# Sixteen column loads of TensorE moved among the singles' products, and weight splits begun one unit sooner

**Trace summary.** How to read it: one execution, slowest core, us unless ns; L and a number is a source line. 1 busy time by engine, 2 the same in 40 slices (tenths; PEclk the granted TensorE clock), 3 DMA queues, 4 the chain that set the end, 5 groups by cost and what they waited for, 6 DMA issues and landing times.

```text
span 146.6 us, 3524 instructions
## 1 busy us (share of the span) xinstructions
PE 142.9 (97%) x942; PEld 133.9 (91%) x942; DVE 111.8 (76%) x267; ACT 96.4 (66%) x208; POOL 67.6 (46%) x112
## 2 busy tenths in 40 slices
PE   7899999999999999999999999999999999999994
PEld 7898887788878999989999999999999999999993
DVE  4798977898577665886786788998798556678784
ACT  3424875445569588777779849879876491975551
POOL 6533986750001258755268746675872457000000
DMA  5970000003998778787357866626999960001213
GB/s 135 318 267 4 2 0 2 0 0 104 315 310 250 248 201 288 239 287 248 92 224 241 249 165 247 217 74 197 312 329 354 358 258 0 4 20 56 72 56 90
DMA packets 16547, 25.04 MB, mean 171 GB/s; under 512 B 1552, under 2 KB 12048, under 8 KB 16528
## 3 DMA queue, kind: packets, MB, share of 16 engines
q1 hardware_dynamic: 16096, 24.68, 51.9%
q10 hardware_dynamic: 432, 0.14, 0.4%
HBM read 19.97 MB, written 1.05 MB: 143 GB/s over the span
## 4 chain that ended last, share of the span: by engine, by line
PE 94%; DMA 3%; SPq 1%; issue 0%; DVE 0%
PE gu L552 15%; PE gu L553 14%; PE gu L554 14%; PE yy L552 8%; PE yy L553 8%; PE yy L554 8%; PE gu L721 7%; PE gu L829 5%; PE yy L766 3%; DMA w<-w0c_dram 3%; PE yy L789 3%; PE yy L864 2%; PE yy L582 2%; PE gu L568 2%; PE gu L766 1%
## 5 line engine op out<-in xcount | busy, mean ns | idle before, releaser
L521 POOL TENSOR_TENSOR split_lo<-raw,split_hi 128x512 fp32r<-128x512 f32 x20 | 25.9, 1293 | 36.3 <-ACT split_hi L958 36.3
L552 PE MATMUL gu<-xd,split_hi 128*128 128x384 f32 (+1 forms) x80 | 25.7, 321 | 0.4 <-issue 0.3
L1333 DVE TENSOR_TENSOR yy<-gelu_s,gu 128x384 f32<-128x384 f32 (+1 forms) x32 | 19.0, 594 | 8.5 <-ACT gelu_s L968 4.9
L553 PE MATMUL gu<-xd,split_hi 128*128 128x384 f32 (+1 forms) x80 | 25.1, 314 | 0.0
L554 PE MATMUL gu<-xd,split_lo 128*128 128x384 f32 (+1 forms) x80 | 25.1, 314 | 0.0
L968 ACT ACTIVATE gelu_s<-gu 128x384 f32<-128x384 f32 (+1 forms) x38 | 20.1, 529 | 6.3 <-PE gu L721 3.3
L984 ACT ACTIVATE prod_hi<-yy 128x384 fp32r<-128x384 f32 (+1 forms) x32 | 16.6, 518 | 11.2 <-DVE yy L1333 10.6
L1338 DVE TENSOR_TENSOR prod_lo<-yy,prod_hi 128x384 fp32r<-128x384 f32 (+1 forms) x32 | 18.9, 589 | 2.4 <-issue 0.7
L914 ACT ACTIVATE gelu_s<-gu 128x512 f32<-128x512 f32 x16 | 9.6, 599 | 13.0 <-PE gu L554 10.3
L528 POOL TENSOR_TENSOR dn_lo<-raw,dn_hi 128x256 fp32r<-128x256 f32 x20 | 14.8, 750 | 4.5 <-ACT dn_hi L976 4.5
L552 PEld LDWEIGHTS gu<-xd,split_hi 128*128 128x128 f32 x80 | 15.1, 188 | 1.4 <-issue 0.9
(11 more groups left out here) (215 smaller groups left out, 335.3 us busy)
## 6 DMA issues: line engine op xcount, KB each, us to landing
raw<-skw_dram SPq DMA_DIRECT2D x16, 768.0 KB, 4.6
xd<-x_hl SPq DMA_DIRECT2D x26, 128.0 KB, 3.3
w<-w_dram SPq DMA_DIRECT2D x6, 386.5 KB, 4.3
raw<-w_dram SPq DMA_DIRECT2D x6, 386.5 KB, 4.5
xT<-xT_dram SPq DMA_DIRECT2D x4, 256.0 KB, 4.7
outT_dram<-x3T SPq DMA_DIRECT2D x15, 64.0 KB, 1.7
xs<-xT SPq DMA_DIRECT2D x6, 64.0 KB, 3.6
w<-w0c_dram SPq DMA_DIRECT2D x1, 256.0 KB, 4.1
```

Of the source, the lines that this page charges most:

```text
L521: pool.tensor_tensor(split_lo[:, t % SPLIT_SLOTS, :], raw[:, i % RAW_SLOTS, h * I:(h + 1) * I], split_hi[:, t % SPLIT_SLOTS, :].bitcast(F3 ...
L552: pe.matmul(out, w_hi, m_hi, start=start, stop=False)
L553: pe.matmul(out, w_hi, m_lo, start=False, stop=False)
L1333: dve.tensor_tensor(out, gelu_s[:, u % 2, 0:n], gu[:, 2 + u % 2, 0:n], ALU.mult).then_inc(ex_prod_done, 1)
```

**Starting point.**

| | before |
|---|---|
| median of 3 runs | 148.44 us (147.59 to 148.55) |
| the profiled execution | 147.88 us |
| its span in the trace | 146.6 us |
| TensorE matmul (PE) busy | 142.9 us, 97% of the span |
| TensorE weight load (PEld) busy | 133.9 us, 91% |
| VectorE (DVE) busy | 111.8 us, 76% |
| ScalarE (ACT) busy | 96.4 us, 66% |
| GpSimd (POOL) busy | 67.6 us, 46% |
| chain of work that ended last | PE 94%, DMA 3% |
| granted TensorE clock | 1.0 |

**Computes.**

```python
# L0: weights mixed by cond_8
x = x + einsum('bnt,bot->bno', x, einsum('bg,got->bot', cond_8, weight * mask)) + bias
# L1: the 2 best of 8 experts for each sequence, and one shared expert (hidden size 512)
mlp = lambda x, g, u, d: (gelu(x @ g) * (x @ u)) @ d
x = x + sum(dense_w[:, e] * mlp(x, skill_e) for e in range(8)) + mlp(x, shared)
# L2: base matrix and 8 rank-16 updates mixed by cond_8
x = x + x @ W_base.T + b_base + 2 * einsum('bter,eor,be->bto', x @ As, Bs, cond_8)
# L3: the best expert alone (hidden size 256)
x = x + (silu(x @ wu + bu) * (x @ wg + bg)) @ wd + bd
```

**Change tried.** The 16 loads of columns leave the shared group and the places between gate and up products. They are now made inside the loop over the four products of a single's bank: before the third gate product, and before the second and the fourth up product, three in each single, until there are 16. Banks 0 and 1 hold gates, 2 and 3 hold ups.

`SPLIT_AT` gives for each split the unit at which ScalarE and GpSimd do it. Before, this was always two units ahead of its use. Now it is three units ahead where the slot's last user lies before that unit, and then stands behind the split of the down weights; 14 of the 20 splits move, and those for units 2, 4, 6, 8, 19 and 32 stay.

```diff
--- before.py
+++ after.py
@@ -72,13 +72,15 @@
         plain_units = [u for u in range(N_UNITS) if ITEMS[unit_item[u]] == "S"]
         split_units = [u for u in fast_units if ITEMS[unit_item[u]] == "F" or unit_half[u] % 2 == 0]
         last_users = [u + 1 if ITEMS[unit_item[u]] == "T" else u for u in split_units]
+        SPLIT_AT = [u - 3 if u >= 4 and last_users[max(t - SPLIT_SLOTS, 0)] < u - 3 else u - 2
+                    for t, u in enumerate(split_units)]
         fast_items = [i for i in range(N_ITEMS) if ITEMS[i] != "S"]
         single_items = [i for i in range(N_ITEMS) if ITEMS[i] == "S"]
         BUILD_UNIT = [u for u in range(2, N_UNITS) if ITEMS[unit_item[u]] == "S"]
         SCALE_AT = {0: (4, 5), 1: (6, 7), 12: (8, 9, 10, 11), 23: (12, 13, 14, 15)}
         LOW_AT = {0: (0, 1), 1: (2, 3), 6: (4,), 7: (5,), 12: (6, 7), 17: (8,), 18: (9,), 23: (10, 11), 24: (12,),
                   27: (13,), 30: (14,), 31: (15,)}
-        COLUMN_AT = [u for u in range(N_UNITS) if ITEMS[unit_item[u]] == "S"][:NC]
+        COLUMNS_IN = [(2,), (1, 3)]
         assert len(BUILD_UNIT) == NG
         assert (n_t, n_d, n_s) == (N_TRIPLE, N_DOUBLE, N_SINGLE) and item_outs[-1] == NP
 
@@ -530,10 +532,12 @@
                                    dn_hi[:, f % DN_SLOTS, :].bitcast(F32), ALU.subtract).then_inc(dn_lo_done, 1)
 
             for u in range(N_UNITS):
-                if u + 2 in split_units:
+                if u + 2 in split_units and SPLIT_AT[split_units.index(u + 2)] == u:
                     split_lo_of(split_units.index(u + 2))
                 if u in split_units:
                     dn_lo_of(split_units.index(u))
+                if u + 3 in split_units and SPLIT_AT[split_units.index(u + 3)] == u:
+                    split_lo_of(split_units.index(u + 3))
 
             def w3_lo(d):
                 w, col = w3_place(doubles3[d])
@@ -634,15 +638,11 @@
                     pe.wait_ge(sh_gelu_done, q - 1)
                 split3(gu[:, c % 2, :], sh_hi[:, 0, ch], sh_lo[:, 0, ch], x_hi[:, tok], x_lo[:, tok],
                        True, True).then_inc(sh_g_done, 1)
-                if g == NG - 1:
-                    l2_column()
                 if not (first and c < 2):
 
                     pe.wait_ge(sh_prod_done, q - 1)
                 split3(gu[:, 2 + c % 2, :], sh_hi[:, 1, ch], sh_lo[:, 1, ch], x_hi[:, tok], x_lo[:, tok],
                        True, True).then_inc(sh_u_done, 1)
-                if g == NG - 1:
-                    l2_column()
 
             def shared_down(g, c, first=False):
                 q = g * NC + c
@@ -717,6 +715,8 @@
                                         xd[:, xt, 0, 0:n_cols].bitcast(F32R), xd[:, xt, 1, 0:n_cols].bitcast(F32R), True, True)
                     else:
                         for c in range(NC):
+                            if c in COLUMNS_IN[bank // 2] and len(columns) < B:
+                                l2_column()
                             c0 = c // 2 * I + first_col + c % 2 * P
                             mm = pe.matmul(gu[:, bank, c * S:(c + 1) * S], raw[:, rt, c0:c0 + P], xs[:, xt, :], start=True, stop=True)
                     return mm
@@ -727,8 +727,6 @@
                 else:
                     pe.wait_ge(ex_gelu_done, u - 1)
                 products(k, 0).then_inc(ex_g_done, 1)
-                if u in COLUMN_AT:
-                    l2_column()
                 if u < 2:
                     pe.wait_ge(sh_prod_done, NG * NC - 1 + u)
                 else:
@@ -999,12 +997,14 @@
                 unit_gelu(u)
                 if u >= N_UNITS - 2:
                     w3_hi(u - (N_UNITS - 2))
-                if u + 2 in split_units:
+                if u + 2 in split_units and SPLIT_AT[split_units.index(u + 2)] == u:
                     split_w(split_units.index(u + 2))
                 for p in SCALE_AT.get(u, ()):
                     lora_scale(p)
                 if u in split_units:
                     split_dn(split_units.index(u))
+                if u + 3 in split_units and SPLIT_AT[split_units.index(u + 3)] == u:
+                    split_w(split_units.index(u + 3))
                 if u in fast_units:
                     unit_hi(u)
 
```

**After the run.** Run time went down by 1.0%.

The kernel after took 146.38 us, median of 4 runs (146.10 to 146.76), beside 148.01 us for the kernel before in 4 runs (147.44 to 148.55). The ratio is 0.9895 with a 95% interval from 0.985 to 0.9939: 1.63 us less by the medians, with 0.9 to 2.2 us inside the interval.

A forecast was written before the change was run, and what follows sets the result against it. The prediction took TensorE to bound the kernel where the change acts. Splits 1.1 us plus column loads 0.15 us made 1.25 us at most, counted as 0.9 us, so 148.44 us became 147.5 us, range 146.8 to 148.8.

The forecast's parts named there:

- a sum of at most 1.25 us off: Over the whole kernel: 1.1 us from the moved splits plus 0.15 us from the column loads, counted as 0.9 us.
- The main cause: At second halves of four triples: TensorE waits for just-split weights, losing 0.56, 0.16, 0.20 and 0.20 us; earlier splits save 1.1 us.
- the releaser: At the worst place, 64.27: TensorE waits for GpSimd's split_lo, which first stood idle 1.46 us waiting for ScalarE's split_hi.
- some of it will turn into waits for products and DVE, so I count 0.9 us: Over the whole sum: of 1.25 us at most, part becomes other waits, leaving 0.9 us.
- the term for the column loads, 0.15 us: Late in shared group 3: two steps stretch from 0.23 to 0.27 and 0.32 us; moving the loads saves 0.15 us.
- three loads hide in a single: In the singles: one load hides among 16 products in 1.95 us, and three were expected to hide nearly as well.
- The rival with starved singles: In singles: three loads starve the queue, costing 2.4 us less 1.1, for 149.7 us; only slower by over 1% got a chance, 0.07.

**Why the prediction was wrong.**

It forecast 147.5 us in a range from 146.8 to 148.8, from a sum of at most 1.25 us off, cut to 0.9. The measured time was 146.38 us, 1.63 us less than the kernel before, whose median is now 148.01. The main cause of the gain is that TensorE no longer waits for freshly split weights at four units, 1.1 to 1.2 us; the rest is the loads' own cost in the shared expert's last group, 0.29 us in the traces, and what executions differ by.

- **The main cause was read rightly and in its full size.** TensorE waited for freshly split weights at the second halves of four triples (units 10, 15, 21 and 34), for 0.56, 0.16, 0.20 and 0.20 us by the prediction's count. With those four splits alone begun one unit sooner (the loads left where they were), the stretch from the first single to L2's products fell from 76.24 to 75.13 us; with all fourteen it was 75.09, and with the ten others alone 76.39. One execution each: the ones in which no split moved differ by 0.05 us there. Timed over 5 executions, the moved splits alone had a ratio of 0.9921 (0.9881 to 0.996), about 1.2 us.
- **The idle time was there, on ScalarE.** ScalarE's part of a split, listed at 0.63 us and taking 0.52 from its start to the next one's, moved ahead of `prod_hi` and of the next unit's gelu, into a wait for VectorE of 0.93 us at unit 10 and 0.56 us at units 21 and 34; at unit 15 it moved ahead of a gelu alone, where ScalarE had idled 0.88 us. GpSimd's part started at unit 10 when GpSimd was free of its instruction before, 0.5 us after ScalarE's had ended, and 1.5 us sooner against the matmul ahead of the unit; its own order didn't change. The prediction had the releaser right, and that the idle time was enough.
- **The step that failed first is "some of it will turn into waits for products and DVE, so I count 0.9 us".** Nothing turned into a wait: the units give back 1.18 us in the trace after, and L2 and L3 behind them take 22.86 us beside 22.85. The idle time that took in the split was at hand in the trace before; the cut of 0.35 us rested on no row. With it gone the forecast would have been 147.2 us, still 0.8 too high.
- **The second is the term for the column loads, 0.15 us.** It was sized from two stretched steps in one trace, late in the shared expert's last group. The same trace holds 0.29 us when the group and the first step of the single are summed, and executions of other kernels with the loads in the same places hold up to 0.65. With the loads moved alone the ratio was 0.996 (0.993 to 0.9991), and the group lost all its stretched steps. The loads share TensorE's queue with its matmuls: with each of the group's twelve made twice, the group took 8.3 us more, and TensorE idled behind the loads. In the trace before they start 0.66 to 1.07 us apart. From the first (35.46) to the first one behind the twelve (44.77) is 9.3 us, where the group's 36 matmuls need 8.16; the queue was 0.92 us ahead of the group's first matmul (36.38), that lead was used up over the four chunks, and the last steps paid the remainder, about 0.2 us. The trace before had the sign, on the side of the weight loads, which the prediction didn't read. Where nothing holds them up, these idle 0.04 us and start 0.22 ahead of their matmul; here they start 0.07 and 0.03 ahead:

```profile
42.46 0.19 PEld L552 LDWEIGHTS gu<-x_hl,sh_hi 128*128 128x128 f32 x1 [0.22 <-issue]
...
43.95 0.19 PEld L552 LDWEIGHTS yy<-prod_hi,sh_hi 128*128 128x128 f32 x1 [0.27 <-issue]
```

- **That three loads hide in a single was right.** A single with three shows 1.95 us, as one with none, and 1.70 us from its first product to the next matmul. (The 16 that the prediction calls products are records, two for each of eight products.) What differs from the shared group is the row of loads: twelve there, at three to each 2.04 us of matmuls. In the kernel after at most six follow one another (43.46 to 47.36), in the first two singles, and the first single with the down products behind it takes 2.48 us (44.35 to 46.83); later singles stand many units apart. That the queue's lead is enough for six is my reading; no run moved that limit.
- **The base was high.** The 148.44 us that the sum started from was the median of three executions; with a fourth it is 148.01, and 24 later ones gave 148.06, from 147.18 up. From 148.0, less 1.1 for the splits, less 0.3 to 0.65 for the loads, is 146.3 to 146.6 us. The range's lower end of 146.8 was missed by these together: 0.4 us of base, 0.35 us of unfounded discount, and the loads. The rival with starved singles did not come about.

**What to carry to other kernels.**

Where an engine works in a fixed order, put work whose inputs are ready ahead of the instruction that waits for another engine; what it is worth was read beforehand here as the sum of the late steps of the engine that sets the end, and it was given in full, 0.52 us of work at a time moving into idle times of 0.56 to 0.93 us. Don't cut such a sum for "new waits" unless a row shows where one would arise. A register load cost TensorE nothing here while its queue was ahead of its array (three in a single, 1.70 us with and without), and some 0.7 us when it was not (24 in a row took 16.98 us): spread the loads, and sum the step times over the whole stretch to price them, since the late steps show only where the lead ran out.

**What the runs showed of the hardware that was not expected.**

TensorE's program is the same in all the kernels here up to shared group 3, the last group of the shared expert, and yet that began between 35.25 and 38.69 us in their eight traces. The difference arises in the first 11 us, where 32 matmul records of 128 columns make the L0 weights; from their end on, all take 27.7 to 28.0 us to the group. TensorE's timeline up to 10 us, first of the kernel with the loads alone moved, then of the one with the ten splits begun sooner that TensorE had not waited for:

```profile
3.50 4.17 PE L571 MATMUL gu<-y_kron,w 128*128 128x128 f32 x32
```

```profile
5.93 4.29 PE L571 MATMUL gu<-y_kron,w 128*128 128x128 f32 x19 [0.31 <-DMA w<-w0c_dram]
```

In the second, 19 of the records, behind eight others and a wait, take longer than all 32 in the first. Step by step, they begin 0.213 us apart and from one moment on 0.112 us; that moment was 4.3 us in the first, about 6.2 in the kernel after, and 9.9 in the second. The granted clock is listed as 1.00 in each of these stretches, so it doesn't show this. In the two executions where it came latest, at 9.9 us here and about 10.1 us with the doubled loads, TensorE had stood idle 0.3 and 0.7 us for the last part of the L0 weights; but it had idled 0.4 us in the trace before as well, and there the change of pace came at 6.1 us. What decides it stays open. The Trainium skill ("TensorE: Matmul & The Clock Gate", section "What's actually happening") says that how many of a kernel's first matmuls run at the slow clock differs from run to run of the same kernel. Moments from 4.3 to 10.1 us for one and the same start agree with that, if the change of pace is one of the clock, which no row here shows. Six of the eight traces began the group within 1.2 us of one another and two were almost 2 us later or more, which is as much as the change is worth, so here a difference is read from the stretches behind it. Each kernel left one trace; that two executions of one kernel differ in the same way is not shown by a pair of them.

A register load is listed at 0.30 us on TensorE's queue, and the next started 0.65 us after it at the earliest, with the load's register arithmetic and its check of bounds listed in between. The Trainium skill ("DMA: Bandwidth & Descriptors", section "Latency and other measured facts") gives a floor of about 600 ns for a tensor load; the listed duration of 0.30 us is under it, and the distance of two loads is near it.
